# Two gated layers on 8 cores: another order of work ahead of the first expert

## The diff under test

The diff moves work of the prologue and of the first twelve units. On TensorE `products` goes ahead of all key products, which are now called pass by pass, the last one after unit 0; three groups of filler matmuls (`keep_clock`) come in early, and one of 4 stands ahead of `products`. The first norm takes its root on ScalarE; VectorE's own root goes. ScalarE loads its Tanh table earlier and a second Sqrt table. The low part of key piece 0 goes to VectorE and that of expert 0's W1 and W0 is halved between the two engines; GpSimd begins its low parts only when the normed input is there. The rows g_init and b_in are loaded by the sync engine's queue ahead of the context, and spread in bank 7. The gate's choice is cut into `choose` and `settle` and dealt over later units, as are its weights, the copies of the keys, and the bias of expert outputs.

```diff
+    POOL_FIRST = {FFN0: 1, FFN0 + 1: 2, KEYS + 1: 3}
+    def shared(self, i):
+        return i in (self.FFN0, self.FFN0 + 1)
     def on_vector(self, i):
-        if i < self.FFN0 + 3:
-            return i in (self.FFN0, self.FFN0 + 1)
+        if i < self.FFN0:
+            return i == self.KEYS
         if i < self.VALUES:
             return (i - self.FFN0) % 3 == 2
...
+    def first_half_low(self, pool, i):
+        pool.wait_ge(self.s_high, 2 * i + 1)
+        self.low_part(pool, i, 0, self.WIDTH // 2, self.WIDTH // self.PIECES).then_inc(self.s_lowp, 1)
+
+    def second_half_low(self, dve, i):
+        dve.wait_ge(self.s_high, 2 * i + 2)
+        self.low_part(dve, i, self.WIDTH // 2, self.WIDTH, self.WIDTH // 2).then_inc(self.s_lowv, 1)
...
         sp.dma_start(S.x[:, :, :], A["x"].rearrange("b p d -> p b d")).then_inc(S.s_x, 16)
+        sp.dma_start(self.rows[0:1, 0, :], row(A["L0_xattn_g_init"][0:D])).then_inc(self.s_rows, 16)
+        sp.dma_start(self.rows[0:1, 1, :], row(A["L0_xattn_b_in"])).then_inc(self.s_rows, 16)
...
-    def keys(self, pe, i, low):
+    def keys(self, pe, i, n):
...
-        if on_vector:
-            dve.wait_ge(self.s_var, NT)
-            S.inverse_roots(dve, self.rstd, self.mv[:, :, 1:2], LN_EPS, self.raw)
-        else:
-            dve.wait_ge(self.s_root, 1)
-            chain.link(dve.reciprocal(self.rstd[:, :], self.rstd[:, :]))
+        dve.wait_ge(self.s_root, 1)
+        chain.link(dve.reciprocal(self.rstd[:, :], self.rstd[:, :]))
...
         @block.gpsimd
-            for i in range(AHEAD):
+            pool.wait_ge(n0.s_z, NT)
+            for i in range(Stream.FFN0, Stream.FFN0 + 2):
+                W.first_half_low(pool, i)
+            W.low(pool, Stream.KEYS + 1)
+            for i in range(Stream.FFN0 + 2, AHEAD):
                 if not W.on_vector(i):
                     W.low(pool, i)
...
         @block.scalar
             dp.squares(act)
+            dp.root(act, 1)
+            S.want_table(act, ACT.Tanh)
             for b in range(NT):
                 kv.context_high(act, b)
-            dp.root(act, 1)
-            split(0)
             dp.gates(act)
             dp.decays(act)
             dp.copy_turned(act)
+            split(0)
+            S.want_table(act, ACT.Sqrt)
             split(1)
-            S.want_table(act, ACT.Silu)
+            n0.root(act)
             split(2)
             n0.high(act)
+            S.want_table(act, ACT.Silu)
             split(3)
             split(4)
...
-                if n < 4:
-                    kv.keys_high(act, n)
-                if n == 3:
+                if 1 <= n < 5:
+                    kv.keys_high(act, n - 1)
+                if n == 7:
                     gate0.turned_difference(act)
...
         @block.tensor
+            S.keep_clock(pe, 6, 3)
             dp.turn_columns(pe)
             dp.sum_lengths(pe)
+            S.keep_clock(pe, 6, 4)
             dp.count_hits(pe)
+            S.keep_clock(pe, 6, 1)
             dp.sum_steps(pe)
             kv.turn(pe)
+            dp.spread_rows(pe)
             dp.turn_tokens(pe)
             dp.turn_weights(pe)
-            dp.spread_rows(pe)
-            S.keep_clock(pe, 7, 4)
-            kv.keys(pe, 0, low=False)
+            S.keep_clock(pe, 6, 4)
             dp.products(pe)
-            kv.keys(pe, 1, low=False)
+            kv.keys(pe, 0, 0)
+            kv.keys(pe, 0, 1)
             n0.turn(pe)
             biases.turn(pe, COLB)
-            kv.keys(pe, 0, low=True)
-            kv.keys(pe, 1, low=True)
+            kv.keys(pe, 1, 0)
+            kv.keys(pe, 1, 1)
+            kv.keys(pe, 0, 2)
             pe.wait_ge(n0.s_lo, 1)
             gate0.logits(pe)
...
                 if n < N0:
                     ffn0.up(pe, n)
+                if n == 0:
+                    kv.keys(pe, 1, 2)
...
         @block.vector
+            dp.mean_squares(dve)
             dp.distances(dve)
-            dp.mean_squares(dve)
             for b in range(NT):
                 kv.context_low(dve, b)
-            dp.scale_weights(dve)
             dp.context(dve)
             dp.picks(dve)
+            dp.scale_weights(dve)
             dp.bias(dve)
+            W.low(dve, Stream.KEYS)
             dp.residual(dve)
-            n0.normalise(dve, on_vector=True)
+            n0.normalise(dve)
             n0.low(dve)
+            W.second_half_low(dve, Stream.FFN0)
             gate0.split(dve)
-            W.low(dve, Stream.FFN0)
+            W.second_half_low(dve, Stream.FFN0 + 1)
             gate0.shifted(dve)
-            W.low(dve, Stream.FFN0 + 1)
...
-                if n < 4:
-                    kv.keys_low(dve, n)
-                if n in (0, 1):
-                    gate0.choose(dve, n)
-                if n == 1:
+                if 1 <= n < 5:
+                    kv.keys_low(dve, n - 1)
+                if n in (2, 5):
+                    gate0.choose(dve, n // 3)
+                if n in (3, 6):
+                    gate0.settle(dve, n // 3 - 1)
+                if n == 6:
                     gate0.differ(dve)
-                if n == 4:
+                if n == 7:
                     gate0.two_weights(dve)
-                if n == 7:
+                if n == 9:
                     gate0.copy_turned(dve)
-                if n == 9:
+                if n == 11:
+                    dve.wait_ge(ffn0.s_y, NT * 2)
                     gate0.add_biases(dve)
...
-                if n >= PER + LAG and mp == LAG:
-                    ffn0.collect(dve, e - 1)
+                if n == 2 * PER or (n >= 2 * PER and mp == LAG):
+                    ffn0.collect(dve, e - 1 if n > 2 * PER else 0)
```

More of the change, by code:

```diff
@@ L118, in link @@
         self.chain.link(ins)
[L120 to L135, removed]
     def want_table(self, act, func):
@@ L215, in high, with low_part @@
         act.activation(self.split[:, i % self.SPLIT, 0, cols], self.source(i)[:, cols], ACT.Copy).then_inc(self.s_high, 1)
+    def low_part(self, eng, i, first, last, width):
+        for at in range(first, last, width):
+            cols = slice(at, at + width)
+            low = eng.tensor_tensor(self.split[:, i % self.SPLIT, 1, cols], self.source(i)[:, cols],
+                                    self.split[:, i % self.SPLIT, 0, cols], ALU.subtract)
+        return low
     def low(self, eng, i):
         eng.wait_ge(self.s_high, 2 * (i + 1))
[L219 to L224, removed]
+        if self.on_vector(i):
+            self.low_part(eng, i, 0, self.WIDTH, self.WIDTH).then_inc(self.s_lowv, 1)
+        else:
+            self.low_part(eng, i, 0, self.WIDTH, self.WIDTH // self.PIECES).then_inc(self.s_lowp, 1)
+    def first_half_low(self, pool, i):
[4 more added lines that the diff above has]
+        self.low_part(dve, i, self.WIDTH // 2, self.WIDTH, self.WIDTH // 2).then_inc(self.s_lowv, 1)
     def ready(self, eng, i):
-        mine = self.on_vector(i)
-        eng.wait_ge(self.s_lowv if mine else self.s_lowp, sum(self.on_vector(j) == mine for j in range(i + 1)))
+        if self.on_vector(i) or self.shared(i):
+            eng.wait_ge(self.s_lowv, sum(self.on_vector(j) or self.shared(j) for j in range(i + 1)))
+        if not self.on_vector(i):
+            eng.wait_ge(self.s_lowp, self.POOL_FIRST.get(i) or sum(not self.on_vector(j) for j in range(i + 1)))
     def part(self, i, a, k, at=0):
@@ L236 @@
 class Depool:
-    WINB, IDXB, ZB, OUTB = 0, 1, 2, 3
+    WINB, IDXB, ZB, OUTB, ROWB = 0, 1, 2, 3, 7
     CONSTS = 11
@@ L277, in __init__ @@
         (self.s_len, self.s_win, self.s_ctx, self.s_rows, self.s_index, self.s_counted, self.s_decay, self.s_wT,
-         self.s_wTs, self.s_ssq, self.s_z, self.s_zt, self.s_ztc, self.s_pick, self.s_out, self.s_var, self.s_root) = (
+         self.s_wTs, self.s_ssq, self.s_z, self.s_zt, self.s_ztc, self.s_pick, self.s_out, self.s_var, self.s_root, self.s_unspread) = (
             c.sem(n) for n in ("len", "win", "ctx", "rows", "index", "counted", "decay", "wT", "wTs", "ssq", "z", "zt",
-                               "ztc", "pick", "out", "var", "root"))
+                               "ztc", "pick", "out", "var", "root", "unspread"))
     def load(self, sp):
         A, S = self.A, self.S
+        row = lambda v: v.rearrange("(a n) -> a n", a=1)
         sp.dma_start(S.x[:, :, :], A["x"].rearrange("b p d -> p b d")).then_inc(S.s_x, 16)
+        sp.dma_start(self.rows[0:1, 0, :], row(A["L0_xattn_g_init"][0:D])).then_inc(self.s_rows, 16)
+        sp.dma_start(self.rows[0:1, 1, :], row(A["L0_xattn_b_in"])).then_inc(self.s_rows, 16)
         sp.dma_start(self.ctx[:, :, :], A["ctx_2048"].rearrange("b p d -> p b d")).then_inc(self.s_ctx, 16)
@@ L297, in load_rows @@
         act.dma_start(self.graw[0:1, 2:4], row(A["g_ffn"])).then_inc(self.s_rows, 16)
-        act.dma_start(self.rows[0:1, 0, :], row(A["L0_xattn_g_init"][0:D])).then_inc(self.s_rows, 16)
-        act.dma_start(self.rows[0:1, 1, :], row(A["L0_xattn_b_in"])).then_inc(self.s_rows, 16)
```

(63 more changed lines are left out.)

## The program it belongs to

```python
# _layernorm: (x - mean) / sqrt(var + 1e-5)
x = x + jnp.tanh(g_xattn[0]) * _L0_xattn_ref(_layernorm(x), ctx_2048, mask, W_in, b_in, g_res, g_init)
x = x + jnp.tanh(g_ffn[0])   * _L0_ffn_ref(_layernorm(x), Wg, bg, W0, b0, W1, b1, W2, b2)
x = x + jnp.tanh(g_xattn[1]) * _L1_xattn_ref(_layernorm(x), ctx_2048, Wq, Wkv, null_kv, Wout, ...)
x = x + jnp.tanh(g_ffn[1])   * _L1_ffn_ref(_layernorm(x), ...)

# _L0_xattn_ref
h = rmsnorm(embeds, g_res) @ W_in.T + b_in
h_patch = rmsnorm(patch_embeds, g_init)          # the context, 512 wide, first 256 kept
# h plus a decaying scan of h_patch over the positions, picked at the patch boundaries

# _L0_ffn_ref: 8 experts of 1024 hidden units, the 2 best of each token are kept
# expert e: (silu(x @ W1[e] + b1[e]) * (x @ W0[e] + b0[e])) @ W2[e] + b2[e]
# _L1_xattn_ref: keys and values are ctx_2048 @ Wkv, 16 heads of 64, one null key
```

## Baseline

| what | value |
|---|---|
| median of 3 runs | 297.65 us (296.72 to 318.18) |
| the profiled execution's own time | 298.72 us |
| span of the slowest core in it (core 3) | 297.0 us, mean granted clock 0.956 |
| spans of the 8 cores | 292.8 to 297.0 us |
| TensorE (PE) busy | 268.2 us, 90% |
| VectorE (DVE), ScalarE (ACT), GpSimd (POOL) busy | 193.0, 186.7, 165.6 us |
| PE in 40 slices of 7.4 us, tenths | 1896787999999899999999999869999889999993 |
| granted clock of PE, same slices | 9999879799999999999999999998999768999998 |
| busy share of the DMA engines, same slices | 6999985877677186658584740750000000000001 |

### Profiler output for the unedited kernel

How to read it: one execution, slowest core, us unless ns; L and a number is a source line. 1 busy time by engine, 2 the same in 40 slices (tenths; PEclk the granted TensorE clock), 3 DMA queues, 4 the chain that set the end, 5 groups by cost and what they waited for, 6 DMA issues and landing times. The chain is left out here.

```text
span 297.0 us, 6662 instructions; the slowest of 8 cores (292.8 to 297.0 us)
## 1 busy us (share of the span) xinstructions
PE 268.2 (90%) x2713; PEld 222.1 (75%) x2713; DVE 193.0 (65%) x373; ACT 186.7 (63%) x320; POOL 165.6 (56%) x177
## 2 busy tenths in 40 slices
PE   1896787999999899999999999869999889999993
PEld 1685576878888788888888766747787566888882
DVE  3758569899477967474644835888588743764443
ACT  2765736959767568585858666657526755974550
POOL 3083686496999996969697707878105000470000
PEclk9999879799999999999999999998999768999998
DMA  6999985877677186658584740750000000000001
GB/s 183 255 262 311 319 203 173 217 221 243 200 253 241 46 291 194 231 156 239 173 266 162 258 165 1 231 197 2 2 2 0 2 3 0 3 2 0 2 0 36
DMA packets 24971, 42.66 MB, mean 144 GB/s; under 512 B 1842, under 2 KB 17260, under 8 KB 24940
## 3 DMA queue, kind: packets, MB, share of 16 engines
q1 hardware_dynamic: 24780, 42.10, 46.6%
q10 hardware_dynamic: 160, 0.14, 0.1%
HBM read 41.97 MB, written 0.26 MB: 142 GB/s over the span
## 5 line engine op out<-in xcount | busy, mean ns | idle before, releaser
L222 POOL TENSOR_TENSOR g_ws_split<-g_ws_raw,g_ws_split 128x512 bf16<-128x512 f32 x104 | 128.4, 1269 | 84.1 <-ACT g_ws_split L215 63.2
L919 PE MATMUL banks<-g_sh_zt,g_ws_split 128*128 128x256 bf16 x960 | 115.0, 276 | 6.3 <-DVE g_e_hg L979 3.8
L919 PEld LDWEIGHTS banks<-g_sh_zt,g_ws_split 128*128 128x128 bf16 x960 | 94.3, 99 | 20.1 <-DVE g_e_hg L979 5.3
L215 ACT ACTIVATE g_ws_split<-g_ws_raw 128x1024 bf16<-128x1024 f32 x72 | 72.0, 1055 | 3.6 <-DMA g_ws_raw<-in_L_xattn_Wkv 3.6
L938 PE MATMUL banks<-g_ws_split,g_e_hg 128*128 128x256 bf16 x576 | 71.5, 276 | 0.7 <-DVE g_e_hg L979 0.7
L938 PEld LDWEIGHTS banks<-g_ws_split,g_e_hg 128*128 128x128 bf16 x576 | 56.8, 99 | 8.3 <-issue 1.0
L979 DVE TENSOR_TENSOR g_e_hg<-banks,g_e_hg 128x512 bf16<-128x512 f32 x48 | 33.0, 688 | 31.3 <-ACT g_e_hg L963 31.1
L973 DVE SCALAR_TENSOR_TENSOR banks<-banks,g_eb_col,g_e_acted 128x256 f32<-128x256 f32 x64 | 28.2, 486 | 26.8 <-PE banks L919 26.8
L963 ACT ACTIVATE g_e_hg<-banks 128x512 bf16<-128x512 f32 x48 | 28.6, 596 | 22.5 <-DVE banks L973 22.0
L957 ACT ACTIVATE g_e_acted<-banks,g_eb_col 128x256 f32<-128x256 f32 x64 | 26.9, 472 | 19.9 <-PE banks L919 19.8
L222 DVE TENSOR_TENSOR g_ws_split<-g_ws_raw,g_ws_split 128x2048 bf16<-128x2048 f32 x10 | 24.7, 2466 | 0.1
(11 more groups left out here) (274 smaller groups left out, 304.6 us busy)
## 6 DMA issues: line engine op xcount, KB each, us to landing
g_ws_raw<-in_L_ffn_W SPq DMA_DIRECT2D x22, 1024.0 KB, 6.4
g_ws_raw<-in_L_ffn_w SPq DMA_DIRECT2D x16, 512.0 KB, 4.2
g_ws_raw<-in_L_xattn_Wkv SPq DMA_DIRECT2D x4, 1024.0 KB, 8.4
g_ws_split<-in_L_ffn_W SPq DMA_DIRECT2D x2, 1024.0 KB, 20.8
g_ws_raw<-in_L_xattn_Wq SPq DMA_DIRECT2D x1, 1024.0 KB, 5.5
g_ws_raw<-in_L_xattn_Wout SPq DMA_DIRECT2D x1, 1024.0 KB, 5.9
dp_ctx<-in_ctx SPq DMA_DIRECT2D x1, 512.0 KB, 6.2
g_sh_x<-in_x SPq DMA_DIRECT2D x1, 256.0 KB, 2.7
```

Source lines behind the costliest of these rows:

```text
L215: act.activation(self.split[:, i % self.SPLIT, 0, cols], self.source(i)[:, cols], ACT.Copy).then_inc(self.s_high, 1)
L222: last = eng.tensor_tensor(self.split[:, i % self.SPLIT, 1, cols], self.source(i)[:, cols], self.split[:, i % self.SPLIT, 0, cols], ALU.su ...
L919: mm = pe.matmul(self.S.ps[:, bank, i * T:(i + 1) * T], self.in_weights(which, wp)[:, k, m * P:m * P + P], self.S.zt[:, ap, k, :], start=( ...
```

## On the chip

The edit cost 2.9% of the run time.

The kernel became slower: 306.23 us median of 5 runs (303.93 to 315.3) against 297.65 us. The ratio is 1.0288, with a 95% interval of 1.0257 to 1.0319. One execution in each of these two sets was disturbed (315.3 and 318.18 us): the medians here and in the table of experiments are of all executions, while the ratios leave disturbed ones out.

A forecast was written before the change was run, and what follows sets the result against it. TensorE, busy without a break after about 55 us, was taken as the bound, so an earlier start of that stretch was the gain: 4.5 to 6 us less at the third down product, about 5 overall; 292.6 us, range 289.5 to 296.5.

The forecast's parts named there:

- the rest of the kernel unchanged: Behind the third down product, where TensorE was taken as busy without a break up to the attention: no further change in time.
- the third down product: In the expert layer: starts at 52 to 53.5 us instead of 57.98, so 4.5 to 6 us less.
- The way to the other side: GpSimd's late start delays weight buffers' release and later transfers; TensorE waits for experts 1 and 2: 299 us.
- The normed input: In the prologue: its root becomes one ScalarE instruction instead of VectorE's hand-made one; no separate size given.
- first up product near 29.5 us, 4.4 earlier: TensorE's first up product, in the prologue, starts near 29.5 us instead of 33.93, without the 2.46 us wait.
- The second up product: Comes near 38 us, since ScalarE converts expert weights until 35.33 us before its first Silu.
- The W0 stall: TensorE's 2.46 us wait for W0's low part goes, that low part being halved between two engines.
- The two row loads ahead of the context: At the kernel's start: these transfers may delay all weights by 0.5 to 1 us.
- The wait for the keys: Unit 4: the keys' low part ends after the multiply that the down product stands behind, 1.5 us more.
- The last pass of the keys: The key products' last pass waits about 1 us for GpSimd.

## Review

### Why the prediction was wrong

The forecast was 292.6 us, 5 us faster; it came to 306.23 us, 8.6 us slower, outside the range. By parts:

**The main cause was not in the sum.** The step that failed is "the rest of the kernel unchanged": the forecast put everything behind the third down product of the expert layer at nothing. Its ground was that TensorE is busy there without a break in the kernel before, which is nearly so (1.66 us idle from 60 to 120 us), but holds only while the weights come as they did. They didn't. The change also moved the low part of one weight piece (W2 of expert 2) on VectorE from unit 6 to unit 8. This piece's raw buffer could be loaded again only when that was done: the next load into it was issued at 83.46 us instead of 70.50, the share of the DMA engines between 60 and 80 us fell from 0.73 to 0.43, ScalarE stood 7.26 us for the piece, and TensorE was idle for 7.24 us between 60 and 120 us instead of 1.66 (on the slowest core of each). With that low part alone put back in unit 6 the ratio to the kernel before was 1.0068 instead of 1.0288 (median 300.57 us), and TensorE had no idle time from 80 to 120 us. The same number changed alone in the kernel before made it 1.0185 times as long (1.0134 to 1.0236). So some 5.5 to 6.5 us of the loss are this one number. The rest of the change still cost about 2 us (0.29 to 1.08%), since the steps below missed their gain.

**The way to the other side had the right mechanism and the wrong engine.** The forecast named late buffer release as the strongest way to a slower kernel, through GpSimd's late start, with 299 us, and gave 0.05 to a kernel slower by over 2%. GpSimd's start did delay the load of a weight piece (piece 7, into the buffer that the second key piece frees) from 25.16 to 35.77 us. With GpSimd starting at once and nothing else changed, the ratio stayed at 1.0296 against 1.0288. What held the stream was VectorE, at the load issued at 83.46 us.

**The normed input came earlier, but the first up product didn't.** The step "first up product near 29.5 us, 4.4 earlier" failed. The input was normed earlier as forecast (the rows at 22.33 us). Behind it in TensorE's program stands the turn of the expert bias rows. Before, they had landed when the normed input came; now TensorE was there first, and waited 2.3 to 3.6 us for them on the eight cores. The 48 key products behind that wait took 7.98 us on the slowest core, at a mean granted clock of 0.68 from 28 to 36 us. The first up product started at 33.1 to 36.8 us on the eight cores, against 32.2 to 34.5 before. Taking this wait away, by turning the rows behind the key products, brought no measured gain in two tries. In one of them a wait of 2.9 us for GpSimd's low part of a key piece took its place on the slowest core; in the other the version that it started from had the wait on only three of the eight cores (0.35 to 2.66 us), so little was there to win. The second up product, forecast near 38 us, started at 41.19 on the slowest core.

**The W0 stall went.** The 2.46 us wait for W0's low part is gone, as forecast, and the 2.17 us wait in unit 3 behind the gate choice is down to 0.24 us. On the slowest core the first two down products follow each other at 46.43 and 50.36 us, where they were at 46.11 and 52.43. The two row loads ahead of the context put off the first weight load by 0.8 us on the slowest core (2.30 to 3.08), inside the forecast 0.5 to 1.

**The wait for the keys was mis-sized.** Forecast at 1.5 us, it took 3.9 us on every core. On the slowest core VectorE makes that low part at 58.01 us, behind the second half of the gate choice (54.54 to 56.58 us, part of the same change) and behind the low part and the multiply of its expert units. The wait ate what was won up to there: the third down product started at 58.75 instead of the forecast 52 to 53.5, and at 56.5 to 58.8 on the eight cores, against 54.3 to 58.0 before. The last pass of the keys, forecast to wait about 1 us for GpSimd, didn't wait on any core.

**Was there a gain at all?** Yes, a small one at the edge of noise. With the low part in unit 6, the key copies in their old units and GpSimd starting at once, the ratio to the kernel before was 0.9955 (0.9917 to 0.9993), 1.3 us or about a quarter of the forecast 5. There the third down product did start 4.6 us earlier on average over the cores, and the cores' spans were 3.3 us shorter on average, but the slowest core, which sets the time, kept less. Moving the key copies without GpSimd's start replaced TensorE's wait for the keys by one of ScalarE of 4.83 us for a transfer; moving GpSimd's start without the key copies left the keys' wait of 3.9 us. Two waits stand on the slowest core of the fastest version and weren't tried: ScalarE's of 3.25 us for a transfer, and TensorE's of 3.14 us for the gate's weights, which are made one unit before their use instead of two. What they cost in the end is not shown.

### What to carry to other kernels

In a kernel that streams weights through a ring of buffers, look up for each buffer the last instruction that frees it. For every operation that a change delays, ask which load waits for it. A low part that no product needs for many microseconds can still be the most urgent work of its engine. When a wait is removed, look for the wait that stands just behind it in the same program: here transfer, keys, low part and gate weights took each other's places, and two edits that brought nothing alone brought about 1% together. The mean of the cores can gain more than the slowest one, and only the slowest counts. A lead won in one place is only kept if each later stage has slack for it.

### What the runs showed of the hardware

VectorE's tiny operations with two inputs of 128x16 (the gate's choice and weights) took 0.17 us while GpSimd was idle and 0.87 to 1.19 us while it made low parts, which makes the place of such a chain matter. From the timeline of the kernel after, core 7, where GpSimd's rows span the slow ones; the reduction at 55.51 us has one input and stayed at 0.17 us:

```profile
53.17 4.49 POOL L208 TENSOR_TENSOR g_ws_split<-g_ws_raw,g_ws_split 128x512 bf16<-128x512 f32 x4 [2.69 <-ACT g_ws_split L203]
...
54.54 0.93 DVE L802 TENSOR_TENSOR g_g_best<-g_g_best,g_g_desc 128x16 f32<-128x16 f32 x1
...
55.51 0.17 DVE L803 TENSOR_REDUCE g_g_top<-g_g_best 128x2 f32<-128x16 f32 x1
...
55.71 0.87 DVE L804 TENSOR_TENSOR g_g_best<-g_g_best,g_g_top 128x16 f32<-128x16 f32 x1
...
70.11 0.17 DVE L802 TENSOR_TENSOR g_g_second<-g_g_second,g_g_desc 128x16 f32<-128x16 f32 x1
...
70.51 0.17 DVE L804 TENSOR_TENSOR g_g_second<-g_g_second,g_g_top 128x16 f32<-128x16 f32 x1
...
70.81 8.95 POOL L208 TENSOR_TENSOR g_ws_split<-g_ws_raw,g_ws_split 128x512 bf16<-128x512 f32 x8 [4.06 <-ACT g_ws_split L203]
...
76.48 1.09 DVE L818 TENSOR_TENSOR g_g_pr<-g_g_best,g_g_val 128x16 f32<-128x16 f32 x1
...
77.50 1.19 DVE L819 TENSOR_TENSOR g_g_rest<-g_g_second,g_g_val 128x16 f32<-128x16 f32 x1
```

The slowest last about as long as one of GpSimd's eight (8.95 / 8 = 1.12 us). The Trainium skill, "SBUF — State Buffer", section "SBUF: two separate sides", says that a VectorE operation with two SBUF inputs and a GpSimd operation that reads SBUF share a pair of ports under an exclusive lock, held for a whole instruction; the trace agrees, with up to 1.19 us beside 1.12. In the forecast the gate's weights had no price. In unit 7 they take from 74.23 to 79.79 us, longer than a unit of 3.9 us, and TensorE waited 1.41 us for them here. TensorE waited 3.14 us for them on the slowest core of the kernel with the low part in unit 6, the key copies in their old units and GpSimd starting at once.
